# Attention block between two layers: interleaving two chunks' products, splitting O, and moving the first expert matmuls

## The chip, the cores and the metric

The kernel runs as one program on all eight cores of one Trainium2 chip. Each core has five engines with queues of their own that work strictly in order: TensorE (PE, with its weight loads shown as PEld), VectorE (DVE), ScalarE (ACT), GpSimd (POOL) and SyncE (SP, which only issues DMAs here). They are tied together by semaphores that the kernel writes by hand. The metric is the device time of the slowest core, in microseconds (us), as the median of several runs.

## The reference

Four residual blocks, each followed by a layer norm over 128 channels, on 32 batches of 256 tokens. The change lies in the third block and in the first steps of the fourth.

```
x = layernorm(x + scan_block(x))            # L0 attention
x = layernorm(x + channel_mix(x))           # L0 ffn
x = layernorm(x + L1_attn(x))               # third block
x = layernorm(x + moe(x) + shared(x))       # fourth block

L1_attn:  q, k, v = sigmoid(4 * (batchnorm(x @ W.T) - 1))   # statistics over all 8192 tokens
          vv  = v_h.T @ v_h                  # per head, over the 256 tokens of a batch
          out = ((q * k) * scale) @ vv       # per head
          return out @ Wp.T + bp
moe:      32 experts, top 6 of 4 of 8 groups by sigmoid(x @ gate_w.T) + e_bias
          h = relu(x @ up_w)**2, weighted, @ down_w; shared expert of width 256 beside it
```

## The kernel before

The first layer (two blocks) runs on every core over all 32 batches, since the batch norm of the third block needs sums over all tokens: it leaves a Gram matrix `gram` (128 x 129, its last column the sums of the channels). From there on a core works on its own 1024 tokens alone, as two chunks of 512 columns (`c` = 0, 1), each of two batches. `second_layer` holds that part. The order of the work is the order in which each engine's block is written; only the expert blocks follow a small formula (`ups`).

The order of steps, with the lines of the kernel before:

- **Statistics.** PE multiplies the three centred weight matrices with `gram` (L1089). DVE forms the variances from three products with the weights (L1344) and a chain of 128x3 instructions (L1348 to L1357), with a power of -0.5 on POOL (L1288) in the middle. Semaphore `dv` counts these DVE steps.
- **q, k, v.** Meanwhile PE forms the raw q and k of both chunks (L1094). ACT applies six sigmoids (L1226). PE turns v (L1098), DVE copies it (L1361).
- **Products.** PE forms v.T v for each batch (`vv`, L1105), DVE masks the heads (`mask`, L1365), PE multiplies with Wp (`into_out`, L1111), ACT copies the result (`mp`, L1231), and PE multiplies q*k (`both` on DVE, L1372) with it (`attend`, L1117). The result O lies in PSUM bank `OP`.
- **Residual and norm.** DVE adds x and bias in four halves (`add_own`, L1383; a half is two of the eight 128-token tiles), the squares are summed (ACT L1234 for chunk 0, DVE L1400 for chunk 1), then `variance` on DVE (L1389), the root on POOL (L1301), and the scaling (`x3k`, ACT L1237 for chunk 0, DVE L1406 for chunk 1).
- **Turn and split.** PE turns x3 (L1126). ACT copies it out of PSUM twice: in fp32 (`x3T`, shown as x_ch, L1240) for the router's logits, and rounded to fp32r (`xh`, shown as x_hi, L1241). DVE makes the rest (`xl`, shown as x_lo, L1409). The up weights are split in the same way, in eight cuts, by ACT (`up_hi`, L1218) and POOL (`up_lo`, L1281).
- **Router and experts.** PE forms the logits (L1136), ACT the scores (L1244), DVE chooses the experts in a long chain (L869 to L913), which PE turns (L918). An expert block's `up` is three fp32r passes: hi by hi (L1085), lo by hi (L1086), hi by lo (L1148), into one of three PSUM banks `U`; ACT applies relu (L1251), the square goes to ACT (L1257) or POOL (L1307), DVE weighs it (L1426), and PE multiplies down (L1169). 18 blocks for each of the two chunks make 36, and `LEAD` = 24 says how many ups run ahead of the first down. The combine weights also go to memory and come back by ten wide DMAs (L1068).
- `keep_clock` (L92) issues matmuls whose result nobody reads.

Most of the tiles from q to `mp` are slices of one buffer and are all shown as `weights_wide`; all PSUM tiles are shown as `bank`.

Of the kernel before, what the change touches and what calls it, by code (L numbers as in the profile page):

```python
# [9 lines left out]
ALU = mybir.AluOpType  # L10
# [3 lines left out]
P = 128  # L14
# [5 lines left out]
CH = 512  # L20
# [905 lines left out]
def second_layer(nc, t, m, bank, out):  # L926
# [4 lines left out]
    with ExitStack() as ctx:  # L931
# [10 lines left out]
        VT, GM, MP, OP, X3, LG = VP, [GW, ST], VP, QP, KP, QP  # L942
# [19 lines left out]
        LEAD, LAG = 24, 3  # L962
# [42 lines left out]
        DV_END = 12  # L1005
# [5 lines left out]
        WARM3 = 2  # L1011

# [66 lines left out]
        def _(e):  # L1079

            def up_high(g):
                c, j = BLOCKS[g]
                if g == NB:
                    e.wait_ge(s_xh, c + 1)
                e.matmul(U[g % 3][:, :], m["up_hi"][:, j, :], xh[c][:, :], start=True, stop=False, skip_group_check=True)  # L1085
                e.matmul(U[g % 3][:, :], m["up_lo"][:, j, :], xh[c][:, :], start=False, stop=False, skip_group_check=True)  # L1086
# [13 lines left out]
            for c in range(OCH):  # L1100
                e.wait_ge(s_vt, c + 1)
                e.wait_ge(dv, DV_END)
                for b in range(BC):
                    for k in range(2):
                        last = e.matmul(GM[c][:, b * P:(b + 1) * P], vt[c][:, 2 * b + k, :], vt[c][:, 2 * b + k, :],  # L1105
                                        start=(k == 0), stop=(k == 1))
                last.then_inc(vv_mm, 1)
            for c in range(OCH):
# [4 lines left out]
            for c in range(OCH):  # L1113
                e.wait_ge(s_qk, c + 1)
                e.wait_ge(s_mp, c + 1)
                for k in range(TT):
                    last = e.matmul(OP[c][:, k * P:(k + 1) * P], qk[c][:, k * P:(k + 1) * P], mp[c][:, k // 2, :], start=True,  # L1117
                                    stop=True)
                last.then_inc(o_mm, 1)
# [406 lines left out]
```

## Time and profile before

| what | value |
|---|---|
| median of 3 runs | 211.56 us (211.43 to 212.74) |
| profiled execution | 211.27 us, span of the slowest core (core 3) 209.5 us |
| spans of the eight cores | 208.2 to 209.5 us |
| busy, share of that span | PE 93%, DVE 77%, ACT 69%, PEld 69%, POOL 55% |
| mean granted TensorE clock, core 3 | 0.996 of full speed |

The times that follow are of core 3, counted from the start of its span. The second layer begins at 123.0 us there. The span leaves out 1.8 us of the profiled execution's time. The share of PE is no measure of useful work in this stretch, since the `keep_clock` matmuls count as busy.

### The profile page before, as it was taken

What the parts mean: (1) busy time and instruction counts of PE and PEld (TensorE: products, weight loads), DVE (VectorE), ACT (ScalarE), POOL (GpSimd) and SP (SyncE); (2) the same over time, 40 slices, a digit from 0 to 9 for tenths busy, and PEclk for the clock granted to TensorE, in tenths of its full rate; (3) what the DMA queues carried; (4) which work ended last, traced back from release to release, by engine and by line L of the source; (5) the groups of instructions that cost most, each with busy time, mean ns of one, the idle gap of its engine ahead of it and who ended that gap; (6) DMA issues with size and microseconds to landing.
All of it is one profiled execution on the core that took longest, in us unless ns stands there. A gap on an engine that the chain in (4) does not pass through costs nothing. (4 is left out here: it accounts for less than half of the span.)

```text
span 209.5 us, 3985 instructions; the slowest of 8 cores (208.2 to 209.5 us)
## 1 busy us (share of the span) xinstructions
PE 195.4 (93%) x1195; PEld 145.2 (69%) x1195; DVE 162.2 (77%) x455; ACT 144.0 (69%) x431; POOL 115.8 (55%) x149
## 2 busy tenths in 40 slices
PE   7789999998999999999999988999999999999980
PEld 6536767876889988999988855778786454554450
DVE  1079769899998999999889955757996645798844
ACT  3157899877979998999986678678997723330200
POOL 7072234789745596876675438836998131231202
PEclk9999999999999999999999999999999999999998
DMA  4999963430140003200000000000000199998101
GB/s 70 282 301 303 268 249 78 84 64 3 39 104 13 2 0 87 68 3 0 0 2 3 2 0 0 5 2 0 0 0 3 25 175 217 215 217 180 40 14 50
DMA packets 9620, 16.58 MB, mean 79 GB/s; under 512 B 1786, under 2 KB 5854, under 8 KB 8958
## 3 DMA queue, kind: packets, MB, share of 16 engines
q1 hardware_dynamic: 9088, 15.80, 29.9%
q0 software_dynamic: 112, 0.39, 1.2%
q8 instruction: 10, 0.16, 0.3%
q10 hardware_dynamic: 398, 0.12, 0.3%
q14 instruction: 12, 0.10, 0.2%
HBM read 13.69 MB, written 0.66 MB: 68 GB/s over the span
## 5 line engine op out<-in xcount | busy, mean ns | idle before, releaser
L1307 POOL TENSOR_TENSOR relu_sq<-relu 128x512 f32<-128x512 f32 x23 | 24.6, 1089 | 23.6 <-ACT relu L1251 23.5
L1251 ACT ACTIVATE relu<-bank 128x512 f32<-128x512 f32 x36 | 20.6, 597 | 15.3 <-PE bank L1148 15.0
L521 ACT ACTIVATE x_tok<-bank,rstd 128x128 f32<-128x128 f32 x64 | 18.2, 366 | 3.2 <-issue 2.7
L134 POOL TENSOR_TENSOR norm_rstd<-norm_var_eps,norm_power 128x4 f32<-128x4 f32 x16 | 19.2, 1200 | 2.0
L777 POOL TENSOR_SCALAR var_eps<-square_sum 128x4 f32<-128x4 f32 x16 | 3.9, 244 | 29.7 <-ACT square_unused L513 29.7
L384 PE MATMUL bank<-squares,k_sq 128*128 128x128 f32 x128 | 17.9, 283 | 1.4 <-DVE k_sq L671 1.2
L786 POOL TENSOR_TENSOR diff<-x_ch_sb 128x512 f32<-128x512 f32 x16 | 18.3, 1141 | 1.2 <-ACT x_ch_sb L527 1.2
L149 ACT ACTIVATE x_tok<-z,norm_rstd 128x128 f32<-128x128 f32 x54 | 17.3, 402 | 1.9 <-POOL norm_rstd L134 1.9
L780 POOL TENSOR_TENSOR rstd<-var_eps,power 128x4 f32<-128x4 f32 x16 | 17.5, 1092 | 1.3
L404 PEld LDWEIGHTS bank<-x_tok 128*128 128x128 f32 x112 | 14.5, 191 | 5.3 <-issue 5.3
L1085 PE MATMUL bank<-x_hi,up_hi 128*128 128x512 f32 x36 | 17.8, 495 | 0.0
L513 ACT ACTIVATE square_unused<-bank 128x128 bf16<-128x128 f32 x64 | 17.1, 303 | 0.8 <-PE bank L346 0.6
L384 PEld LDWEIGHTS bank<-squares,k_sq 128*128 128x128 f32 x128 | 15.5, 191 | 2.8 <-DVE k_sq L671 2.5
L317 PE MATMUL bank<-wd_centered,x_ch 128*128 128x128 f32 x128 | 17.3, 278 | 0.0
L375 PEld LDWEIGHTS bank<-squares,xr 128*128 128x128 f32 x128 | 15.9, 192 | 1.9 <-issue 1.6
L375 PE MATMUL bank<-squares,xr 128*128 128x128 f32 x128 | 16.9, 275 | 0.0
L317 PEld LDWEIGHTS bank<-wd_centered,x_ch 128*128 128x128 f32 x128 | 15.6, 192 | 1.6 <-issue 0.8
L369 PE MATMUL bank<-xk,squares 128*128 128x512 f32 x32 | 16.4, 595 | 0.0
L513 ACT ACTIVATION_READ_ACCUMULATOR square_unused<-bank 128x1 f32 x64 | 15.1, 236 | 0.0
L663 DVE SCALAR_TENSOR_TENSOR xk<-diff,channel_columns,x_ch_sb 128x512 f32<-128x512 f32 x16 | 11.9, 745 | 3.8 <-POOL diff L786 3.5
L404 PE MATMUL bank<-x_tok 128*128 128x129 f32 x112 | 14.8, 276 | 0.0
L1148 PE MATMUL bank<-x_lo,up_hi 128*128 128x512 f32 x36 | 14.3, 397 | 0.0
(227 smaller groups left out, 500.5 us busy)
## 6 DMA issues: line engine op xcount, KB each, us to landing
weights_wide<-combine_rows SPq DMA_DIRECT2D x10, 512.0 KB, 14.4
x_ch<-in_xT SPq DMA_DIRECT2D x3, 1024.0 KB, 12.7
h_stacked<-h_hi SPq DMA_DIRECT2D x24, 64.0 KB, 2.0
up_raw<-in_up SPq DMA_DIRECT2D x1, 1152.0 KB, 18.2
dn<-in_dn SPq DMA_DIRECT2D x1, 1152.0 KB, 20.0
x_ch<-in_xT SPq DMA_DIRECT2D x2, 512.0 KB, 8.3
h_stacked<-h_lo SPq DMA_DIRECT2D x12, 64.0 KB, 2.0
out<-up_raw SPq DMA_DIRECT2D x4, 128.0 KB, 1.9
```

Source lines behind the costliest of these rows:

```text
L134: pool.tensor_tensor(self.rstd[par][:, :], self.ve[par][:, :], self.power[:, :], ALU.pow).then_inc(self.rstd_done, 1)
L317: last = e.matmul(Y[p][:, k * P:(k + 1) * P], xT[:, c * CH + k * P:c * CH + (k + 1) * P], wd[:, :], start=(k == 0), stop=False, skip_group ...
L375: last = e.matmul(RP[:, k * P:(k + 1) * P], xr[p][:, k * P:(k + 1) * P], sq("W_r"), start=True, stop=True)
L384: last = e.matmul(VP[:, k * P:(k + 1) * P], k2[p][:, k * P:(k + 1) * P], sq("W_v"), start=True, stop=True)
L404: last = e.matmul(GP[:, 0:D + 1], normed(c)[:, k, 0:D], normed(c)[:, k, :], start=(c == 0 and k == 0), stop=(c == NCH - 1 and k == TT - 1) ...
L513: e.activation(junk[:, k, :], Y[p][:, k * P:(k + 1) * P], ACT.Square, accum_out=ss[p][:, k:k + 1]).then_inc(s_ss, 1)
L521: e.activation(x1k[c % 3][:, k, :], Y[p][:, k * P:(k + 1) * P], ACT.Copy, scale=rstd1[p][:, k:k + 1]).then_inc(normed1, 1)
L780: e.tensor_tensor(rstd1[p][:, :], ve1[p][:, :], power[:, :], ALU.pow).then_inc(s_rstd1, 1)
L786: e.tensor_tensor(bv(diff[p][:, :]), x1T[p][:, :, 1:T + 1], x1T[p][:, :, 0:T], ALU.subtract).then_inc(s_diff, 1)
L1085: e.matmul(U[g % 3][:, :], m["up_hi"][:, j, :], xh[c][:, :], start=True, stop=False, skip_group_check=True)
L1251: e.activation(r[g % NR][:, :], U[g % 3][:, :], ACT.Relu).then_inc(s_r, 1)
L1307: e.tensor_tensor(h2[g % NH][:, :], r[g % NR][:, :], r[g % NR][:, :], ALU.mult).then_inc(s_h2, 1)
```

## The change

It touches `second_layer` alone.

- The Gram products are split: first three matmuls with the one column of sums, into `ST`, then three with the other 128 columns, each into a bank and with a semaphore count of its own. The raw k matmuls come behind both raw q matmuls and wait until DVE has read the last of those banks (`PRODUCTS` = 6 steps of `dv`).
- The products of the two chunks are interleaved on PE, O goes into four banks in halves with a semaphore count each, and `add_own` waits for its half.
- Two fp32 filler matmuls become one, eight fillers between the transposes become four, and the two fillers at the logits go.
- ACT copies `xh` of chunk 0 first, then waits for `xl` before it makes `x3T` of chunk 0; for chunk 1 it keeps `x3T` first.
- PE runs up(0) ahead of the logits of chunk 0, and up(1) between the transposes and the logits of chunk 1. The weights of the shared expert, which up(0) and up(1) use, become cut 0, so that the cuts are waited for one by one. `LEAD` becomes 26.
- POOL adds the bias first, splits one cut, waits for both `both` steps, splits two more, takes the roots, waits for x3 of chunk 1, and splits the other five.

```
-        LEAD, LAG = 24, 3
+        LEAD, LAG = 26, 3
-        VT, GM, MP, OP, X3, LG = VP, [GW, ST], VP, QP, KP, QP
+        VT, GM, MP, X3, LG = VP, [GW, ST], VP, KP, QP
+        OP, WG = [QP[0], GW, QP[1], ST], [GW, KP[0], KP[1]]
-        NW, HI_EARLY, LO_EARLY = 8, 5, 2
+        NW, HI_EARLY, LO_EARLY = 8, 5, 3
-        cut = lambda n, j: m[n][:, :, :].rearrange("p a b -> p (a b)")[:, j * WW:(j + 1) * WW]
+        cut = lambda n, i: m[n][:, :, :].rearrange("p a b -> p (a b)")[:, (i - 1) % NW * WW:((i - 1) % NW + 1) * WW]
+        cuts_for = lambda j: 1 if j * P // WW == NW - 1 else min(NW, (j * P + P - 1) // WW + 2)
...
             for b in range(3):
-                last = e.matmul(ST[:, b * (P + 1):(b + 1) * (P + 1)], m["wct"][:, b, :], m["gram"][:, :], start=(b == 0),
-                                stop=True, skip_group_check=True)
+                last = e.matmul(ST[:, b:b + 1], m["wct"][:, b, :], m["gram"][:, P:P + 1], start=(b == 0), stop=True,
+                                skip_group_check=True)
             last.then_inc(sums_mm, 1)
-            for c in range(OCH):
-                for w, bank in (("Wq", QP), ("Wk", KP)):
+            for b in range(3):
+                e.matmul(WG[b][:, 0:P], m["wct"][:, b, :], m["gram"][:, 0:P], start=True, stop=True).then_inc(sums_mm, 1)
+            for w, bank in (("Wq", QP), ("Wk", KP)):
+                for c in range(OCH):
+                    if w == "Wk":
+                        e.wait_ge(dv, PRODUCTS)
...
+            e.wait_ge(dv, DV_END)
+            vv(0, 0)
+            vv(0, 1)
+            vv(1, 0)
+            into_out(0)
+            vv(1, 1)
+            attend(0)
+            attend(1)
+            into_out(1)
+            attend(2)
+            attend(3)
+            e.wait_ge(w_hi, HI_EARLY)
+            keep_clock(e, sq("ident"), m["x2T"][:, 0:CH], VP[1], 1)
+            turn_x3(0, True)
+            up(0)
+            logits(0)
+            turn_x3(1, False)
+            up(1)
+            logits(1)
...
+            e.wait_ge(x3_turned, 1)
+            turned_high(0)
+            e.wait_ge(s_xl, 1)
+            turned_out(0)
+            e.wait_ge(x3_turned, 2)
+            turned_out(1)
+            turned_high(1)
...
+            weights_low(0)
+            e.wait_ge(s_qk, OCH)
+            for j in range(1, LO_EARLY):
                 weights_low(j)
             for n in range(NHALF):
                 c, _, ts = half(n)
                 e.wait_ge(s_ve, n + 1)
                 e.tensor_tensor(rstd[c][:, ts], ve[c][:, ts], power[:, 0:HT], ALU.pow).then_inc(s_rstd, 1)
+            e.wait_ge(normed3[1], TT)
+            for j in range(LO_EARLY, NW):
+                weights_low(j)
...
-                e.wait_ge(o_mm, c + 1)
-                e.tensor_tensor(z[c][:, ts, :], tv(OP[c][:, :])[:, ts, :], m["tok"][:, c * TT:(c + 1) * TT, 0:D][:, ts, :],
+                e.wait_ge(o_mm, n + 1)
+                e.tensor_tensor(z[c][:, ts, :], tv(OP[n][:, :])[:, ts, :], m["tok"][:, c * TT:(c + 1) * TT, 0:D][:, ts, :],
```

**PE at the products.** Bank7 and bank5 take v.T v of chunk 0 and 1, bank0 and bank1 the product with Wp, bank6 and bank2 O. Before, from the second chunk's v.T v on:

```order
L1105 MATMUL bank5<-weights_wide 128x128 [waits bn_step,v_tok_done]
L1105 MATMUL bank5<-weights_wide 128x128 x3
L1111 MATMUL bank0<-wp_centered,weights_wide 128x128 [waits vvm_done]
L1111 MATMUL bank0<-wp_centered,weights_wide 128x128
L1111 MATMUL bank1<-wp_centered,weights_wide 128x128 [waits vvm_done]
L1111 MATMUL bank1<-wp_centered,weights_wide 128x128
L1117 MATMUL bank6<-weights_wide 128x128 [waits mp_done,qk_done]
L1117 MATMUL bank6<-weights_wide 128x128 x3
L1117 MATMUL bank2<-weights_wide 128x128 [waits mp_done,qk_done]
L1117 MATMUL bank2<-weights_wide 128x128 x3
```

Both products with Wp stood ahead of both chunks' O. The same place after the change, where L1110 is v.T v, L1118 the product with Wp and L1126 O:

```order
L1110 MATMUL bank5<-weights_wide 128x128 [waits v_tok_done]
L1110 MATMUL bank5<-weights_wide 128x128
L1118 MATMUL bank0<-wp_centered,weights_wide 128x128 [waits vvm_done]
L1118 MATMUL bank0<-wp_centered,weights_wide 128x128
L1110 MATMUL bank5<-weights_wide 128x128 [waits v_tok_done]
L1110 MATMUL bank5<-weights_wide 128x128
L1126 MATMUL bank6<-weights_wide 128x128 [waits mp_done,qk_done]
L1126 MATMUL bank6<-weights_wide 128x128
L1126 MATMUL bank7<-weights_wide 128x128 [waits mp_done,qk_done]
L1126 MATMUL bank7<-weights_wide 128x128
L1118 MATMUL bank1<-wp_centered,weights_wide 128x128 [waits vvm_done]
L1118 MATMUL bank1<-wp_centered,weights_wide 128x128
```

Chunk 0's O moved ahead of chunk 1's product with Wp, and half of chunk 1's v.T v moved behind chunk 0's product with Wp.

**PE at the logits.** Bank3 and bank4 take the turned x3 of chunk 0 and 1, bank6 and bank2 the logits. Before, from the last transpose on:

```order
L1126 MATMUL bank4<-squares,weights_wide 128x128 [waits normed3_1]
L92 MATMUL bank1<-up_hi 128x512
L1136 MATMUL bank6<-gate_T,x3_ch0 128x32 [waits x3_copied]
L1136 MATMUL bank6<-gate_T,x3_ch0 128x32 x3
L1085 MATMUL bank0<-x3_hi0,up_hi 128x512 [waits x3_hi_done,weights_lo]
L1086 MATMUL bank0<-x3_hi0,up_lo 128x512
L92 MATMUL bank1<-up_hi 128x512
L1136 MATMUL bank2<-gate_T,x3_ch1 128x32 [waits x3_copied]
L1136 MATMUL bank2<-gate_T,x3_ch1 128x32 x3
L1148 MATMUL bank0<-x3_lo0,up_hi 128x512 [waits x3_lo_done,weights_lo]
```

After the change, from the last transpose of chunk 0 on:

```order
L1135 MATMUL bank3<-squares,weights_wide 128x128 [waits normed3_0]
L1086 MATMUL bank0<-x3_hi0,up_hi 128x512 [waits weights_hi,x3_hi_done]
L1089 MATMUL bank0<-x3_hi0,up_lo 128x512 [waits weights_lo]
L1150 MATMUL bank0<-x3_lo0,up_hi 128x512 [waits x3_lo_done]
L1141 MATMUL bank6<-gate_T,x3_ch0 128x32 [waits x3_copied]
L1141 MATMUL bank6<-gate_T,x3_ch0 128x32 x3
L1135 MATMUL bank4<-squares,weights_wide 128x128 [waits normed3_1] x4
L1086 MATMUL bank1<-x3_hi0,up_hi 128x512 [waits weights_hi]
L1089 MATMUL bank1<-x3_hi0,up_lo 128x512 [waits weights_lo]
L1150 MATMUL bank1<-x3_lo0,up_hi 128x512
L1141 MATMUL bank2<-gate_T,x3_ch1 128x32 [waits x3_copied]
L1141 MATMUL bank2<-gate_T,x3_ch1 128x32 x3
```

The transposes of chunk 1 moved from in front of chunk 0's logits to behind them, and the rest of up(0) and all of up(1) moved ahead of chunk 1's logits.

**ACT behind the transposes.** Before:

```order
L1240 ACTIVATE x3_ch0<-bank3 128x512 [waits x3_turned]
L1241 ACTIVATE x3_hi0<-bank3 128x512
L1240 ACTIVATE x3_ch1<-bank4 128x512 [waits x3_turned]
L1241 ACTIVATE x3_hi1<-bank4 128x512
L1244 ACTIVATE scores<-bank6 128x128 [waits logits_mm]
L1244 ACTIVATE scores<-bank2 128x128 [waits logits_mm]
L1251 ACTIVATE relu0<-bank0 128x512 [waits up_mm]
```

After the change:

```order
L1265 ACTIVATE x3_hi0<-bank3 128x512 [waits x3_turned]
L1262 ACTIVATE x3_ch0<-bank3 128x512 [waits x3_lo_done]
L1262 ACTIVATE x3_ch1<-bank4 128x512 [waits x3_turned]
L1265 ACTIVATE x3_hi1<-bank4 128x512
L1276 ACTIVATE scores<-bank6 128x128 [waits logits_mm]
L1276 ACTIVATE scores<-bank2 128x128 [waits logits_mm]
L1283 ACTIVATE relu0<-bank0 128x512 [waits up_mm]
```

The fp32 copy of chunk 0 moved behind its rounded copy and now waits for DVE's `xl`; the scores still stand ahead of the first relu. DVE's own order of steps (`both`, `mask`, `add_own`, `variance`, `x3k`, `xl`) has not moved.

## Rows read from the trace of the kernel before

**Rows 1.** Engines by stretch: busy us (and instructions), granted clock, DMA.

```profile
core 3: us, PE busy (x) PEld busy (x) DVE busy (x) ACT busy (x) POOL busy (x), PEclk, DMA share, GB/s
0.00:10.00 10.00, 7.56 (x33) 5.56 (x34) 1.03 (x12) 2.44 (x6) 4.59 (x11) 1.00 0.72 165
...
139.00:143.00 4.00, 4.00 (x28) 3.57 (x28) 1.94 (x4) 2.34 (x6) 0.00 (x0) 1.00 0.00 0
143.00:160.00 17.00, 17.00 (x74) 13.59 (x73) 16.23 (x67) 16.79 (x34) 16.59 (x16) 1.00 0.00 0
...
205.00:209.00 4.00, 0.00 (x0) 0.00 (x0) 1.57 (x6) 0.00 (x0) 0.81 (x2) 0.85 0.22 66
```

**Rows 2.** Chain that ended last: start us, us, engine, tile, line.

```profile
132.73 2.02 PE bank L1117 x16
...
142.38 0.23 PE bank L1085
...
159.84 1.72 PE bank L1169 x4
161.55 0.46 PE bank L918 x8
```

**Rows 3.** ACT by time, 131 to 145 us.

```profile
131.02 1.13 ACT L1218 ACTIVATE up_hi<-up_raw 128x288 fp32r<-128x288 f32 x3
132.20 0.83 ACT L1231 ACTIVATE weights_wide<-bank 128x256 f32<-128x256 f32 x2
134.43 0.31 ACT L1234 ACTIVATE square_unused<-weights_wide 128x128 bf16<-128x128 f32 x1 [1.39 <-DVE weights_wide L1383]
...
138.07 0.60 ACT L1240 ACTIVATE x_ch<-bank 128x512 f32<-128x512 f32 x1 [0.47 <-PE bank L1126]
138.56 0.59 ACT L1241 ACTIVATE x_hi<-bank 128x512 fp32r<-128x512 f32 x1
...
142.10 0.28 ACT L1244 ACTIVATE scores<-bank 128x128 f32<-128x128 f32 x1 [1.31 <-PE bank L1136]
142.42 1.99 ACT L1251 ACTIVATE relu<-bank 128x512 f32<-128x512 f32 x3
```

**Rows 4.** DVE by time: 129 to 143 us, the router's last step, block 30's weighing.

```profile
129.92 1.15 DVE L1372 TENSOR_TENSOR weights_wide<-weights_wide 128x512 f32<-128x512 f32 x1
...
133.97 1.32 DVE L1383 TENSOR_TENSOR weights_wide<-bank,x_own_tok 128x256 f32<-128x256 f32 x3 [1.31 <-PE bank L1117]
135.20 0.16 DVE L1389 TENSOR_SCALAR var_eps<-square_sum 128x2 f32<-128x2 f32 x1
...
138.30 0.48 DVE L1406 TENSOR_SCALAR weights_wide<-weights_wide,rstd 128x128 f32<-128x128 f32 x2 [0.18 <-POOL rstd L1301]
139.19 0.69 DVE L1409 TENSOR_TENSOR x_lo<-bank,x_hi 128x512 fp32r<-128x512 f32 x1 [0.40 <-ACT x_hi L1241]
...
159.85 1.01 DVE L913 CAST combine_parts<-combine_rest 128x256 bf16<-128x256 f32 x1
...
195.51 0.68 DVE L1426 TENSOR_TENSOR x_own_tok<-weights_wide,relu_sq 128x512 f32<-128x512 f32 x1
```

**Rows 5.** POOL by time, 123 to 146 us.

```profile
132.07 2.75 POOL L1281 TENSOR_TENSOR up_lo<-up_raw,up_hi 128x288 fp32r<-128x288 f32 x3
...
143.09 1.17 POOL L1307 TENSOR_TENSOR relu_sq<-relu 128x512 f32<-128x512 f32 x1 [4.82 <-ACT relu L1251]
```

**Rows 6.** PE by time, at three places.

```profile
8.72 0.64 PE L303 MATMUL bank<-x_ch,w_delta_b 128*32 128x256 f32 x8 [1.25 <-DMA x_ch<-in_xT]
...
127.86 1.32 PE L1098 MATMUL bank<-squares,weights_wide 128*128 128x128 f32 x8 [0.45 <-ACT weights_wide L1226]
...
139.50 0.97 PE L1136 MATMUL bank<-gate_T,x_ch 128*128 128x32 f32 x8
```

**Rows 7.** Ten wide DMAs: issue us, and us to landing.

```profile
L1068 SPq DMA_DIRECT2D weights_wide<-combine_rows x10: 599/701/1976, 165.7 to 173.8; - x10
...
DMA to landing us min/median/max: 6.5/14.4/20.5
```

More of the change, by code:

```diff
@@ L1099, in _, with vv, into_out @@
                 last.then_inc(v_turned, 1)
-            for c in range(OCH):
+            def vv(c, b):
                 e.wait_ge(s_vt, c + 1)
[L1102 to L1108, printed above, removed]
+                for k in range(2):
+                    last = e.matmul(GM[c][:, b * P:(b + 1) * P], vt[c][:, 2 * b + k, :], vt[c][:, 2 * b + k, :],
+                                    start=(k == 0), stop=(k == 1))
+                if b == BC - 1:
+                    last.then_inc(vv_mm, 1)
+            def into_out(c):
                 e.wait_ge(s_vvm, c + 1)
@@ L1112, in _, with attend, turn_x3 @@
                 last.then_inc(m_mm, 1)
-            for c in range(OCH):
+            def attend(n):
+                c = n // OCH
                 e.wait_ge(s_qk, c + 1)
                 e.wait_ge(s_mp, c + 1)
-                for k in range(TT):
-                    last = e.matmul(OP[c][:, k * P:(k + 1) * P], qk[c][:, k * P:(k + 1) * P], mp[c][:, k // 2, :], start=True,
-                                    stop=True)
-                last.then_inc(o_mm, 1)
-            keep_clock(e, sq("ident"), m["x2T"][:, 0:CH], VP[0], WARM3)
-            e.wait_ge(w_hi, HI_EARLY)
-            for c in range(OCH):
-                for k in range(TT):
-                    keep_clock(e, m["up_hi"][:, 0, :], m["up_hi"][:, 0:TT, :].rearrange("p a c -> p (a c)"), VP[1], 1)
+                for k in half(n)[1]:
+                    last = e.matmul(OP[n][:, k * P:(k + 1) * P], qk[c][:, k * P:(k + 1) * P], mp[c][:, k // 2, :],
+                                    start=True, stop=True)
+                last.then_inc(o_mm, 1)
+            def turn_x3(c, fill):
+                for k in range(TT):
+                    if fill:
+                        keep_clock(e, m["up_hi"][:, 0, :], m["up_hi"][:, 0:TT, :].rearrange("p a c -> p (a c)"), VP[1], 1)
                     e.wait_ge(normed3[c], k + 1)
@@ L1127, in _, with logits @@
                 last.then_inc(x3_turned, 1)
-            for c in range(OCH):
-                if c:
-                    e.wait_ge(w_lo, NW)
-                    e.wait_ge(s_xh, 1)
-                    up_high(0)
-                keep_clock(e, m["up_hi"][:, 0, :], m["up_hi"][:, 0:TT, :].rearrange("p a c -> p (a c)"), VP[1], 1)
+            def logits(c):
                 e.wait_ge(s_x3, c + 1)
@@ L1140, in up @@
                 c, j = BLOCKS[g]
-                if c == 0:
-                    e.wait_ge(w_lo, (j * P + P - 1) // WW + 1)
-                if g > 0:
-                    need(e, s_r, g - 2)
-                    up_high(g)
+                need(e, s_r, g - 2)
+                up_high(g)
                 if g % NB == 0:
@@ L1283, in _ @@
             e.memset(power[:, :], -0.5).then_inc(power_set, 1)
-            for j in range(LO_EARLY):
-                weights_low(j)
             e.wait_ge(power_set, 1)
@@ L1289, in _ @@
             e.wait_ge(dv, DV_END)
-            for j in range(LO_EARLY, HI_EARLY):
-                weights_low(j)
             for c in range(OCH):
@@ L1295, in _ @@
                                 ALU.add).then_inc(own_ready, 1)
-            for j in range(HI_EARLY, NW):
+            weights_low(0)
+            e.wait_ge(s_qk, OCH)
+            for j in range(1, LO_EARLY):
                 weights_low(j)
```

34 lines of the change are left out of this document (20 added, 14 removed).

## The prediction

> **What bounds the kernel now.** I read the engines by stretch first, then the chain of waits, then each engine by time. From 139 to 160 us PE counts as busy all the time, at a granted clock of 1.00 [rows 1]. But the chain splits that time in two. From 142.38 us on it is PE alone, up after up: to 159.84 us it runs 25 ups of three passes each, 17.46 / 25 = 0.70 us an up, 0.23 us a pass; then two downs, and at 161.55 us the turn of the router's result [rows 2]. From there to the end PE stays the bound. Ahead of 142.38 us PE is fed step by step: it waits for ACT at the transposes of v, DVE waits for PE at O, ACT waits for PE at the copies [rows 3, 4, 6], and filler matmuls stand in the holes. So the gap ends where PE can run ups without waiting, and what counts is the useful PE work done by then. I take up(3) as the mark, the fourth up: before, it begins at 142.38 + 2 x 0.70 = 143.78 us (142.38 is the start of up(1)). Wherever it begins in the changed kernel, the end moves with it, provided PE then runs on without waits.
>
> **The change part by part.**
>
> **Statistics, q, k, v.** Three more matmuls are six more passes on PE. No row shows a pass of one column; a pass of 32 columns takes 0.97 / 8 = 0.12 us and one of 128 columns 2.02 / 16 = 0.13 [rows 2, 6], so the six cost between nothing and 0.8 us. Their first cover is the 0.45 us that PE idles ahead of the transposes of v, for ACT's sigmoid [rows 6]. What may be left over, 0.35 us, falls into the path v, vv, mask, Wp. That path ends at the copy `mp` of chunk 0, and ACT is held there by three cuts of `up_hi` until 131.02 + 1.13 = 132.15 us; `mp` starts at 132.20 [rows 3]. The new wait of k for DVE's products holds back only the transposes of v behind it on PE. I take 0, so `mp` of chunk 0 ends at 132.59 and O begins at 132.73 as before [rows 2, 3]; the ends are 0 and +0.3.
>
> **GpSimd's parts.** The q*k product of chunk 0 took 1.15 us where the same shape from the same buffer takes 0.68 [rows 4]; POOL was working beside it. In the changed kernel POOL is idle at most of that time, so up to 0.47 us is saved on DVE here. It only lengthens DVE's idle time, because O waits for `mp` on ACT, not for q*k. I count 0. The Trainium skill, "SBUF — State Buffer", section "Who interferes with whom", says that a VectorE instruction with two inputs in SBUF and a GpSimd instruction that reads SBUF exclude each other, and that the second one stands still until the first ends; the 1.15 against 0.68 us agrees. By that rule alone one would book the 0.47 us as a gain; the order of waits here turns it into idle time.
> POOL's last five cuts wait for x3 of chunk 1, at about 139.6 us, and cost 2.75 / 3 = 0.92 us each at most [rows 5], so they end by 144.2. The up that needs the first of them is up(6), far behind, and POOL's first square (143.09 before) [rows 5] can't begin before the first relu, which comes at 144.4 to 145.0 below. Cost 0. Queued behind the other new wait of POOL (both q*k products) are two cuts and the roots: about 133.3 + 2 x 0.92 = 135.1 us, ahead of the first `variance`. Cost 0.
>
> **O in halves, chunk 0 first.** This is where I see the first loss. PE does eight passes of O for chunk 0 from 132.73 to about 133.7, and only then the product with Wp of chunk 1: four passes and their drain, 0.6 us, to 134.3. ACT copies it (`mp`, 0.4 us, half of the 0.83 for two) to 134.75; with the 0.14 us from the end of `mp` to O that the rows show (132.59 to 132.73), O of chunk 1 begins at 134.88. Before, DVE's `add_own` began 1.24 us after O did, behind eight passes (132.73, 133.97) [rows 2, 4]; behind four it is 1.24 - 4 x 0.11 = 0.8. So `add_own`(2) begins at 135.67. It was the third of the three in 133.97 + 1.32, beginning at about 134.86. That is 0.8 us later. `add_own`(0) does come earlier by about 0.45 us, but its successor on the path, `variance`(0), stands behind `add_own`(2) in DVE's order, which has not changed; and ACT's squares stand behind `mp` of chunk 1. So `variance`(0) moves from 135.20 to 136.0 [rows 4], and the roots, both `x3k`, and the end of the norm (138.30 + 0.48 = 138.78) [rows 4] move by the same 0.8, to 139.58. The transposes of chunk 0 were done when ACT began at 138.07 [rows 3]; now 138.87.
>
> **Copies and transposes.** From here in order, with durations from rows 3, 4 and 6 and 0.04 us a hand-over. `xh` of chunk 0: 138.87 to 139.46. `xl`: DVE is busy with x3 of chunk 1 until 139.58, then 0.69, to 140.27. up(0) ends with it, in PE time that is free. `x3T` of chunk 0 now waits for `xl`: 140.31 to 140.91. Logits of chunk 0: 140.95 to 141.92. The four transposes of chunk 1, which before ran beside all this, stand behind them on PE: to 142.4. `x3T` of chunk 1: 142.45 to 143.05, with up(1) on PE beside it. Logits of chunk 1: 143.1 to 144.07. Scores: 144.1 to 144.4, against 142.10 to 142.38 before [rows 3]. The first relu stands behind both scores on ACT: 144.4 to 145.0, against 142.42.
>
> **The sum.** up(3) needs the first PSUM bank back, so the first relu: it starts at 145.05, and its first pass takes 0.1 us more than in a running row, 145.15. Against 143.78 that is **+1.4 us**. Fillers that go (two passes of 0.43 and six of 0.23 us) give nothing, since PE waits at every step of this chain.
> What is late next: 25 ups and two downs from 145.15 end at 164.3. The router's chain took from 142.38 to 159.85 + 1.01 = 160.86, 18.5 us [rows 3, 4]; from 144.4 it ends at 162.9, ahead of PE. With 24 ups of lead it would have been a tie at 162.9, so the two more ups of lead cover this delay and gain nothing beyond. The wide DMAs follow the turn, 2.75 us later than before; the last landed by 173.8 + 20.5 = 194.3 [rows 7], now 197.05, and DVE weighs block 30, the first to need it, at 195.51 + 1.4 = 196.9 [rows 4]. It waits 0.15 us, several blocks ahead of PE, so 0.
> The profiled execution took 211.27 us, so 212.7 for one like it; against the median of the runs, 211.56, it is 211.56 + 1.4 = **213.0 us**. The bounds of the unknown costs are +0.9 (the copies' hand-overs at nothing, and O of chunk 1 0.3 earlier) and +1.9 (the six passes uncovered, +0.3, and hand-overs twice as long).
>
> **The rivals.**
> *Fillers were on the path (faster).* PE counts as busy for 4.00 of 4.00 us [rows 1], and a reader may take it as the bound of the gap too. Then what counts is PE time: 2 x 0.43 + 6 x 0.23 = 2.2 us of fillers go, up to 0.8 us of new passes come, and the kernel gains 1.5 us: 210.1. It decides at the transposes: if PE reaches them later than x3 is there, the fillers cost time. For it: the rows show no idle time of PE there. Against it: ACT and DVE wait for each other in every step that I listed. Chance 0.10.
> *ACT sets the pace of the ups.* ACT is busy 16.79 of 17 us [rows 1], and its first relu moves from 142.42 to 144.4. If it can't catch up, the whole 2.0 us stays: 213.55. Against it: three relus in 1.99 us [rows 3] include waits for PE. Chance 0.12.
> *The clock falls.* With fewer fillers PE stands still several times between 134 and 145 us, up to 0.9 us at once by the times above. The granted clock was 1.00 over the first 10 us, with a wait of 1.25 us in them [rows 1, 6], and fell only behind PE's last instruction (0.85 over 205 to 209) [rows 1]. If it fell to its lower level of 1.2 GHz for the first three ups, each would take 1.4 instead of 0.7 us: 213.0 + 2.1 = 215.1. Chance 0.07. The Trainium skill, "TensorE: Matmul & The Clock Gate", section "A second HAM failure mode: psum-queue depth-cycling", says that many short idle times of PE between groups of matmuls can make its clock fall and rise again and again; by it this rival would be the likelier one, and the rows of the first stage are what I hold against it.
> *It doesn't reach the end, or reaches it late.* If the router's result or the wide DMAs come another 1 us late, their cover of 1.4 us and 0.15 us is used up and PE waits behind the turn: about 214. Chance 0.05.
>
> **How the numbers follow.** My forecast, 213.0, has 0.62, and 0.04 are left for what I don't see. The range for 8 in 10 takes in the forecast with its bounds (212.4 to 213.5), ACT's pace, part of the late router, and half of the way down to the fillers' rival, in case some of them were on the path: 210.8 to 214.4. A measurement of this kernel can tell about 1% from no change, 2.1 us, so faster means below 209.45 and slower above 213.68. Faster: a part of the first rival, 0.04. Slower: the clock 0.07, the late router 0.04, the upper edge of the forecast and of ACT's pace 0.08, together 0.19. Within 1%: 0.77.
>
> **What would show it.** In the changed profile: `add_own` of chunk 0 earlier than 133.97, but the first `variance` later than 135.20; `x3T` of chunk 0 beginning only behind `xl`; the scores of chunk 1 at about 144 and not 142.1; PE standing still for some 0.4 us ahead of the fourth up; the ups then at 0.70 us; the router's last step ahead of the downs. I am wrong if the first `variance` comes by 135.2, if the scores come by 142.5, or if the granted clock in 135 to 146 us is below 1.00.

## The result: slower by more than the forecast

The changed kernel took 216.02 us (median of 4 runs, 215.39 to 217.23) beside 212.15 us (4 runs, 211.43 to 213.56) before: ratio 1.0169, 95% interval 1.0119 to 1.0220. The forecast was 213.0 us, its range ended at 214.4. Ratios here and below leave out executions in which one die ran longer at a lower clock or whose time lay over 1.5% above the fastest of their kernel; medians take in all, and the counts of records further down all but two executions of before near 243.5 us. The profiled execution took 217.23 us. First its cores, the span and the mean granted clock of each:

```profile
core 0: 213.2 us, clock 0.977
core 1: 210.0 us, clock 0.993
core 2: 210.4 us, clock 0.993
core 3: 215.4 us, clock 0.969
...
core 5: 213.4 us, clock 0.977
core 6: 209.5 us, clock 0.995
core 7: 213.3 us, clock 0.983
```

Before, all eight lay within 208.2 to 209.5 us. Now cores 1, 2, 4 and 6 are 1.0 to 1.8 us longer than before, and the other four 4.1 to 5.9 us, at a lower clock. Core 1 and core 0 by stretch, same columns as [rows 1]:

```profile
core 1: us, PE busy (x) PEld busy (x) DVE busy (x) ACT busy (x) POOL busy (x), PEclk, DMA share, GB/s
...
135.00:139.00 4.00, 2.96 (x13) 1.47 (x11) 3.07 (x17) 1.99 (x6) 3.37 (x5) 1.00 0.03 8
139.00:142.00 3.00, 2.87 (x18) 2.09 (x18) 0.00 (x0) 1.36 (x3) 3.00 (x5) 1.00 0.00 0
142.00:149.00 7.00, 6.92 (x33) 5.48 (x34) 6.17 (x17) 6.49 (x15) 5.37 (x7) 1.00 0.00 0
...
core 0: us, PE busy (x) PEld busy (x) DVE busy (x) ACT busy (x) POOL busy (x), PEclk, DMA share, GB/s
...
139.00:142.00 3.00, 2.67 (x16) 1.92 (x16) 0.88 (x3) 0.75 (x2) 2.68 (x4) 0.97 0.01 3
142.00:149.00 7.00, 7.00 (x23) 5.80 (x22) 4.14 (x7) 4.24 (x10) 3.77 (x5) 0.52 0.00 0
149.00:160.00 11.00, 11.00 (x49) 8.91 (x48) 10.44 (x59) 10.89 (x21) 10.17 (x10) 1.00 0.00 0
```

Before, PE counted as busy without a break from 139 us on [rows 1]; now it stands still for 1.04 us in 135 to 139 us and again for 0.13 us. On core 0 the clock is 0.52 of full speed in 142 to 149 us, the 1.2 GHz level, and PE runs 23 matmuls where core 1 runs 33. The record of the clock has core 0 at 0.50 from 141.8 to 148.7 us, core 5 from 142.1 to 148.9, core 3 from 126.9 to 130.3. It also has falls in the first layer, whose code is the same: core 3 from 17.6 to 24.5 us, core 7 from 18.1 to 21.6. Ahead of 206 us there is no other fall. Core 3, which set the time of this execution, did not fall where cores 0 and 5 did: its fall in the second layer began 0.9 us behind its first Gram matmul, ahead of the idle time that the new order opened, and no other profile has one there. In the four executions together 12 of 32 records of a core's run have a mean clock below 0.980.

So the steps are compared on cores whose clock did not fall. The table gives the median over those cores, in us behind the core's first Gram matmul (122.55 us before, 122.14 now).

| step | before | changed | difference | forecast |
|---|---|---|---|---|
| `mask` of chunk 0 starts | 7.92 | 7.49 | -0.43 | |
| `mp` of chunk 0 starts | 9.13 | 8.81 | -0.33 | 0 |
| `mp` of chunk 1 starts | 9.58 | 10.96 | +1.38 | |
| first `variance` | 12.13 | 12.62 | +0.49 | +0.8 |
| `x3T` of chunk 0 | 15.00 | 16.81 | +1.82 | +2.2 |
| `x3T` of chunk 1 | 16.38 | 19.05 | +2.66 | |
| second scores end | 19.30 | 21.09 | +1.80 | +2.0 |
| up(3) | 20.53 | 21.63 | +1.10 | +1.4 |
| up(25) | 35.89 | 37.07 | +1.18 | +1.4 |
| router's last step ends | 37.78 | 41.07 | +3.29 | +2.0 |
| last stage (`down_last`) | 78.02 | 79.48 | +1.46 | +1.4 |

The rows of core 1 behind it (first Gram matmul at 122.16 us), DVE first, in the form of [rows 4]:

```profile
128.86 0.77 DVE L1406 TENSOR_TENSOR weights_wide<-weights_wide 128x512 f32<-128x512 f32 x1
129.65 0.42 DVE L1399 SCALAR_TENSOR_TENSOR weights_wide<-bank,squares 128x256 f32<-128x256 f32 x1
...
132.29 0.87 DVE L1417 TENSOR_TENSOR weights_wide<-bank,x_own_tok 128x256 f32<-128x256 f32 x2
134.43 0.42 DVE L1417 TENSOR_TENSOR weights_wide<-bank,x_own_tok 128x256 f32<-128x256 f32 x1 [1.27 <-PE bank L1126]
134.78 0.16 DVE L1423 TENSOR_SCALAR var_eps<-square_sum 128x2 f32<-128x2 f32 x1
...
137.81 0.48 DVE L1440 TENSOR_SCALAR weights_wide<-weights_wide,rstd 128x128 f32<-128x128 f32 x2 [0.18 <-POOL rstd L1331]
...
143.95 1.13 DVE L875 TENSOR_TENSOR pair_sum<-biased 128x128 f32<-128x128 f32 x1
```

`add_own` of both halves of chunk 0 is done at 133.16; `variance`(0) waits behind `add_own`(2), and that waits 1.27 us for O of chunk 1. ACT, as in [rows 3]:

```profile
130.96 0.40 ACT L1254 ACTIVATE weights_wide<-bank 128x256 f32<-128x256 f32 x1
133.12 0.38 ACT L1254 ACTIVATE weights_wide<-bank 128x256 f32<-128x256 f32 x1 [1.76 <-PE bank L1118]
...
137.62 0.60 ACT L1265 ACTIVATE x_hi<-bank 128x512 fp32r<-128x512 f32 x1 [0.50 <-PE bank L1135]
138.97 0.60 ACT L1262 ACTIVATE x_ch<-bank 128x512 f32<-128x512 f32 x1 [0.76 <-DVE x_lo L1443]
141.21 0.60 ACT L1262 ACTIVATE x_ch<-bank 128x512 f32<-128x512 f32 x1 [1.64 <-PE bank L1135]
...
142.97 0.28 ACT L1276 ACTIVATE scores<-bank 128x128 f32<-128x128 f32 x1 [0.51 <-PE bank L1141]
143.15 1.57 ACT L1283 ACTIVATE relu<-bank 128x512 f32<-128x512 f32 x3
```

ACT waits ahead of the rounded copy of chunk 0, of both fp32 copies and of the second scores, 1.64 us for chunk 1's transposes alone. PE (matmul rows as in [rows 6]):

```profile
133.64 1.13 PE L1126 MATMUL bank<-weights_wide 128*128 128x128 f32 x8 [0.56 <-ACT weights_wide L1254]
...
138.26 0.50 PE L1086 MATMUL bank<-x_hi,up_hi 128*128 128x512 f32 x1 [0.69 <-ACT x_hi L1265]
...
139.62 1.08 PE L1141 MATMUL bank<-gate_T,x_ch 128*128 128x32 f32 x8
140.54 0.64 PE L1135 MATMUL bank<-squares,weights_wide 128*128 128x128 f32 x4
```

The transposes of chunk 1, whose x3 was ready at 138.29 (137.81 + 0.48 in DVE's rows), stand behind the logits of chunk 0 until 140.54. Further on, the router's last step and the turn of its result on PE:

```profile
162.21 1.01 DVE L913 CAST combine_parts<-combine_rest 128x256 bf16<-128x256 f32 x1
163.28 0.65 PE L918 MATMUL bank<-identity_bf,combine_parts 128*96 128x128 bf16 x8
```

### The profile page after: what moved, and what is told of

Its sections match the earlier page's. It is cut to its first block and busy times, and to the rows that moved or that the text cites. A ratio compares the mean times of both kernels' runs of the same rounds, so it can differ in the third digit from the quotient of the medians.

```text
span 215.4 us, 3980 instructions; the slowest of 8 cores (209.5 to 215.4 us)
## 1 busy us (share of the span) xinstructions
PE 200.0 (93%) x1193; PEld 147.1 (68%) x1193; DVE 162.2 (75%) x455; ACT 143.1 (66%) x431; POOL 113.9 (53%) x149
## 5 line engine op out<-in xcount | busy, mean ns | idle before, releaser
L521 ACT ACTIVATE x_tok<-bank,rstd 128x128 f32<-128x128 f32 x64 | 18.1, 366 | 1.2 <-issue 1.2
L149 ACT ACTIVATE x_tok<-z,norm_rstd 128x128 f32<-128x128 f32 x54 | 17.3, 401 | 1.9 <-POOL norm_rstd L134 1.9
L384 PE MATMUL bank<-squares,k_sq 128*128 128x128 f32 x128 | 17.8, 282 | 0.7 <-DVE k_sq L671 0.6
L1086 PE MATMUL bank<-x_hi,up_hi 128*128 128x512 f32 x36 | 17.4, 482 | 0.8 <-ACT x_hi L1265 0.7
L317 PE MATMUL bank<-wd_centered,x_ch 128*128 128x128 f32 x128 | 17.3, 278 | 0.3 <-POOL wd_centered L802 0.3
L780 POOL TENSOR_TENSOR rstd<-var_eps,power 128x4 f32<-128x4 f32 x16 | 16.5, 1030 | 1.3
```

The lines of the kernel that those rows point to most:

```text
L317: last = e.matmul(Y[p][:, k * P:(k + 1) * P], xT[:, c * CH + k * P:c * CH + (k + 1) * P], wd[:, :], start=(k == 0), stop=False, skip_group ...
L384: last = e.matmul(VP[:, k * P:(k + 1) * P], k2[p][:, k * P:(k + 1) * P], sq("W_v"), start=True, stop=True)
L521: e.activation(x1k[c % 3][:, k, :], Y[p][:, k * P:(k + 1) * P], ACT.Copy, scale=rstd1[p][:, k:k + 1]).then_inc(normed1, 1)
```

## The experiments

Eleven runs, one of them (5) of the changed kernel itself: 1 to 4 on one chip, 5 to 11 on another, each beside the kernel before. The table gives the differences to before, on cores whose clock did not fall; the router's length, from the end of the second scores to its last step; the time with its ratio; and in how many records of a core's run the mean clock was below 0.980. That takes about 8.5 us at half speed (0.02 x 213 / 0.5), wherever they lie: mostly a fall of 6.8 us and the stretch of up to about 4 us at half speed that ends every span. A record does not tell where in the program its core fell; only a profile does.

| kernel | `variance`(0) | scores | up(3) | router | last stage | time, ratio (95%) | below 0.980 |
|---|---|---|---|---|---|---|---|
| before | 12.13 | 19.30 | 20.53 | 18.5 | 78.02 | 213.07; 213.29; 212.55 | 2 of 232; 11 of 272; 3 of 168 |
| 1 fillers | +0.49 | +1.80 | +1.11 | 20.0 | +1.49 | 215.17, 1.0122 (1.0076 to 1.0167) | 1 of 48 |
| 2 before, fewer fillers | 0.00 | -0.70 | -0.71 | 18.5 | -0.70 | 212.18, 0.9970 (0.9937 to 1.0002) | 0 of 96 |
| 3 pairs | -0.75 | +0.59 | -0.10 | 20.0 | +0.26 | 214.56, 1.0045 (1.0008 to 1.0082) | 2 of 96 |
| 4 transposes | +0.49 | +0.46 | +0.46 | 19.5 | +0.45 | 213.75, 1.0043 (1.0008 to 1.0079) | 0 of 96 |
| 5 changed again | +0.48 | +1.79 | +1.10 | 20.0 | +1.47 | 215.44, 1.0090 (1.0056 to 1.0124) | 24 of 104 |
| 6 both orders | -0.75 | -0.76 | -0.77 | 19.5 | -0.75 | 212.84, 0.9977 (0.9940 to 1.0014) | 4 of 96 |
| 7 old tail | -0.75 | -1.46 | -1.46 | 20.6 | -1.21 | 211.53, 0.9950 (0.9917 to 0.9983) | 4 of 96 |
| 8 late fillers | +0.49 | +1.80 | +1.11 | 20.0 | +1.48 | 215.01, 1.0071 (1.0029 to 1.0112) | 0 of 96 |
| 9 low parts | -0.72 | -1.44 | -1.44 | 18.5 | -1.46 | 211.97, 0.9896 (0.9839 to 0.9954) | 1 of 48 |
| 10 pairs, no fillers | -0.75 | +0.59 | -0.11 | 20.0 | +0.26 | 214.77, 1.0062 (1.0015 to 1.0109) | 21 of 96 |
| 11 LEAD 24 | -0.74 | -1.45 | -1.45 | 18.5 | -1.47 | 211.50, 0.9922 (0.9880 to 0.9964) | 2 of 96 |

**1. Fillers into the changed kernel.** `FILL` stands for the `keep_clock` call on `up_hi`, with its bank and count; they come to seven matmuls, where the expectation counts six. The wait for `w_hi` moves ahead of the products.

```
+            FILL(KP[0], 2)
             attend(2)
             attend(3)
             keep_clock(e, sq("ident"), m["x2T"][:, 0:CH], VP[1], 1)
+            FILL(VP[1], 1)
             turn_x3(0, True)
+            FILL(VP[1], 2)
             up(0)
+            FILL(VP[1], 1)
             logits(0)
...
+                if g == 3:
+                    FILL(GW, 1)
                 need(e, s_r, g - 2)
```

> The changed kernel with six filler matmuls (two ahead of the last two O halves, one more ahead of the first transposes, two behind them, one ahead of the first logits, one ahead of up(3)), each put where the trace of the changed kernel shows TensorE idle for 0.3 to 0.7 us, so that no step of the path should move. Theory A (the clock): the change took eight fillers and opened idle time, the granted clock fell to 0.50 in the second layer on three of eight cores and the slowest core lost about 3 us by it; with the fillers back no core falls between 127 and 150 us and the time is that of before plus the 1.4 us that the order costs: 213.0 to 213.8 beside 212.1. Rival B (the falls are chance, as those of the first layer, whose code did not change): they stay at the same rate, 215 to 216.5. The first variance stays at 12.6 us and the first last-stage down at 79.5 us behind the first Gram matmul under both.

No step moved by more than 0.03 us, and the profile has no fall in the second layer. But the time missed A's 213.0 to 213.8 and lies in B's range: before itself took 213.07 on this chip, and in the profile two cores fell in the first layer (17.0 to 23.9 us, 17.4 to 20.9) and set the slowest span, 213.1 us. To judge the fillers, the changed kernel had to run on the same chip as they (5, 8).

**2. The kernel before with fewer fillers.**

```
-        WARM3 = 2
+        WARM3 = 1
...
-                    keep_clock(e, m["up_hi"][:, 0, :], ..., VP[1], 1)
+                    if c == 0:
+                        keep_clock(e, m["up_hi"][:, 0, :], ..., VP[1], 1)
                     e.wait_ge(normed3[c], k + 1)
...
-                keep_clock(e, m["up_hi"][:, 0, :], ..., VP[1], 1)
                 e.wait_ge(s_x3, c + 1)
```

> The kernel before, in its own order, with the fillers alone cut down as in the change: one filler instead of two behind O, none at the second chunk's transposes, none ahead of the logits. Theory A (the clock): some cores fall to 0.50 between 130 and 150 us and the slowest core loses up to 3 us: 213 to 215.5. Rival B (chance, or the order itself): no fall that before does not show, 211.7 to 212.7, and the last stage starts within 0.2 us of before. A miss of A here would say that the idle time of the new order, not the missing fillers, is what the clock answers to.

Theory A missed: no core's mean is below 0.980. So fewer fillers alone do not bring the clock down: from 13 to 17 us behind the first Gram matmul PE stands still for 0.71 us here and for 1.03 us in the changed kernel. B held for the clock and the time and missed the steps: everything from the second logits on comes 0.70 us earlier. In the old order the fillers did cost time on the path: each stood in PE's row ahead of a transpose or of the logits, which then began 0.48 us (chunk 0) and 0.70 us (chunk 1) later.

**3. Products in pairs**, with the fillers of 1 (those ahead of `attend`(2) left out):

```
             vv(1, 0)
-            into_out(0)
             vv(1, 1)
+            into_out(0)
+            into_out(1)
             attend(0)
             attend(1)
-            into_out(1)
```

> The changed kernel with the fillers of the first experiment and the products back in pairs (all four vv, then both into_out, then the four O halves). Theory A (chunk 0 first costs by chunk 1: the second mp comes 1.4 us later, the DVE's third residual add waits for it and the first variance waits behind that add): the second mp comes back by 1.0 to 1.4 us, the first variance moves from 12.6 to 11.6 to 12.0 us behind the first Gram matmul, and all later steps follow by 0.6 to 1.0: 212.2 to 212.9. Rival C (the variance only follows the first halves of O and the squares, which now come 0.3 us later): variance and end stay within 0.3 us of the kernel with fillers alone.

A holds for the steps, which moved further than it said: `mp` of chunk 1 is back by 1.35 us, `variance`(0) by 1.24, up(3) by 1.21. The first variance, in DVE's rows of core 2 (first Gram matmul at 122.45 us):

```profile
132.60 1.32 DVE L1422 TENSOR_TENSOR weights_wide<-bank,x_own_tok 128x256 f32<-128x256 f32 x3 [0.74 <-PE bank L1126]
133.83 0.16 DVE L1428 TENSOR_SCALAR var_eps<-square_sum 128x2 f32<-128x2 f32 x1
```

Three `add_own` run in a row again, as in [rows 4], but begin 0.75 us earlier: 0.31 of that is the earlier `mp` of chunk 0, which leaves 0.44 for the halves once chunk 1 is not held up (four passes of O at 0.11 us). The time, 214.56, missed its range. In the profile single cores fell in the first layer (18.4 to 21.8 us and 17.8 to 21.2); whether that explains the median is not shown.

**4. Transposes of chunk 1 ahead**, with all fillers of 1:

```
             turn_x3(0, True)
             FILL(VP[1], 2)
+            turn_x3(1, False)
             up(0)
             FILL(VP[1], 1)
             logits(0)
-            turn_x3(1, False)
-            up(1)
             logits(1)
+            up(1)
```

> The changed kernel with the fillers of the first experiment and chunk 1's four transposes ahead of up(0) and both logits ahead of up(1). Theory A (the loss behind the statistics is that chunk 1's transposes wait in TensorE's row for logits(0), which wait for the fp32 copy that now comes last): the second fp32 copy moves from 19.05 to 17.3 to 17.6 us behind the first Gram matmul, the second scores from 21.1 to 19.0 to 19.5, up(3) from 21.6 to 19.9 to 20.4, and the last stage by 1.2 to 1.7 us: 211.5 to 212.4. Rival D (the fp32 copy behind the high and low parts is itself the loss, or GpSimd's low parts or the relus set up(3)): up(3) gains less than 0.5 us and the time stays within 0.5 us of the kernel with fillers alone.

`x3T` of chunk 1 came at 17.31 (A: 17.3 to 17.6). Behind it A had the direction right and the size too large: the scores at 19.75, 1.34 us earlier than in 1, up(3) at 20.99, 0.65 us earlier, since the first relu still stands behind both scores, and the last stage 1.04 us earlier; the time, 213.75, is above A's 212.4. Rival D, less than 0.5 us, falls.

**5. The changed kernel again**, no edit.

> The changed kernel itself, once more, beside the kernels with fillers. Theory A (idle time without fillers lets the granted clock fall in the second layer): on this chip too the falls come back: in a fifth to a half of the records of a core's run the mean clock is below 0.980, where the changed kernel with six more fillers had one in 48 and the kernel before two in 232; 215 to 217. Rival B (the chip on which the change was first timed fell by itself): a share as with the fillers and 214.5 to 215.2.

A holds: 24 of 104, beside 11 of 272 before on the same chip. The profile has cores 5 and 6 at 0.50 from 141.3 to 148.2 us and from 141.0 to 147.8. With 13 runs beside 35 the ratio is 1.0090: the loss is nearer to 2 us than to the 3.9 of the first comparison.

**8. Four of the seven fillers**, the three ahead of `attend`(2) and ahead of the first transposes left out.

> The changed kernel with four of the six fillers: two behind the first transposes, one ahead of the first logits, one ahead of up(3); none ahead of them. It tells which of the idle time lets the clock fall. Theory A1 (the stretch just ahead of the fall, 135 to 142 us, decides): falls as rare as with all six. Rival A2 (the idle time between the products, 131 to 135 us, counts as well): falls on some cores, a share of means below 0.980 between a tenth and that of the changed kernel. No step of the path moves: last stage 1.4 to 1.5 us later than before on cores whose clock did not fall.

A1 holds: 0 of 96, beside 24 of 104 of 5 on the same chip, with the same steps within 0.02 us. So the fillers behind the first transposes, ahead of the first logits and ahead of up(3) keep the clock up there. It does not mean that no core falls: counted by span, 2.4 us or more above the median of the undisturbed cores of the kernel's profile, it is 10 of 96 records here, 24 of 272 of before and 32 of 104 in 5, and the profile of 8 has falls in the first layer alone. What that is worth: the mean core span fell from 211.34 to 210.73 us, the time from 215.44 to 215.01. A likely reason for so little is that the slowest of eight cores often has a fall in the first layer anyway, as in this profile.

**10. Pairs without added fillers**: the edit of 3 alone.

> The third experiment without the added fillers: the products in pairs, so that TensorE's idle time between them is that of before, and behind the statistics the order and the few fillers of the change. Theory A1 (the idle time at the transposes and the first logits lets the clock fall): falls at 139 to 146 us come at a rate like the changed kernel's (24 of 104 means of a core's run below 0.980), time 214.5 to 216.5. Rival A2 (both idle stretches are needed): falls as rare as with fillers, time 213 to 214.5. The steps are those of the third experiment: first variance at 11.4 us, last stage 0.2 to 0.3 us later than before on cores whose clock did not fall.

A1 holds: 21 of 96, where 3, with fillers, had 2 of 96 (on the other chip); by span it is 24 and 10 of 96. The idle time that the new order of the products opened is not needed for the fall. Core 1, by stretch:

```profile
131.00:135.00 4.00, 3.93 (x32) 3.52 (x31) 2.75 (x8) 2.99 (x13) 1.56 (x3) 1.00 0.00 0
135.00:139.00 4.00, 2.97 (x13) 1.46 (x11) 3.06 (x17) 2.27 (x8) 3.36 (x5) 1.00 0.04 8
139.00:142.00 3.00, 2.87 (x15) 2.46 (x16) 0.00 (x0) 0.90 (x2) 3.00 (x5) 0.75 0.00 0
142.00:149.00 7.00, 7.00 (x25) 5.78 (x24) 4.79 (x7) 4.75 (x11) 3.44 (x4) 0.62 0.00 0
```

The clock falls (0.75, then 0.62) right behind the stretch in which PE stood still, and is back while the ups run without waits.

**6. Both orders**, 3 and 4 in one kernel.

> Both orders of the third and the fourth experiment at once, with the fillers behind and ahead of the transposes. Theory A (two losses in a row, which add up): first variance 11.4 us behind the first Gram matmul, second scores end at 18.4 to 18.8 (before 19.3, changed 21.1), up(3) at 19.7 to 20.0, last stage 0.6 to 0.9 us earlier than before; undisturbed cores near 208.1, time 212.0 to 212.7 beside 212.9 of before. Rival D (one of the two hides the other, or the router on VectorE, beside GpSimd's squares, ends last and gives it all back): up(3) earlier by less than 0.3 us than before, or the last stage no earlier than before.

The two losses add up: 1.24 + 1.04 us of 3 and 4 against 2.24 us here (from +1.49 to -0.75). The time, 212.84, is 0.1 us above A's range and not measurably below before.

**7. The old tail**: the front of 3, and behind the statistics the old order with the change's few fillers.

```
             turn_x3(0, True)
-            up(0)
-            logits(0)
             turn_x3(1, False)
-            up(1)
+            logits(0)
+            up_high(0)
             logits(1)
+            up_last(0)
+            up(1)
...
-            turned_high(0)
-            e.wait_ge(s_xl, 1)
             turned_out(0)
+            turned_high(0)
```

> What the change does ahead of the statistics (O in halves, the split of the Gram products) with the products in pairs, and behind them the order of before: fp32 copy first, both sets of transposes, logits(0), up(0)'s first two passes, logits(1); fillers as few as in the change. Theory A: the gain of the halves (first variance 0.75 us earlier) and the 0.70 us that the fillers of before cost on the path add up: second scores end at 17.7 to 18.1, up(3) at 18.9 to 19.3, last stage 1.2 to 1.6 us earlier than before, undisturbed cores near 207.4, time 211.2 to 212.0; the clock does not fall in the second layer, since TensorE's idle stretches are shorter than in the change. Rival D (the router or GpSimd takes back what is won ahead of it): up(3) as told, the last stage less than 0.8 us earlier.

A holds, and it beats both kernels: its ratio to before has an interval that ends at 0.9983, and the changed kernel took 215.44 us on this chip. The scores come 1.46 us earlier: 0.75 ahead of the statistics, as in 3, and 0.70 of the fillers, as in 2. But 0.28 us of that are lost at the turn, since the router took 20.6 us. DVE on core 2:

```profile
140.56 0.78 DVE L874 TENSOR_TENSOR pair_max<-biased 128x128 f32<-128x128 f32 x1
141.27 1.12 DVE L875 TENSOR_TENSOR pair_sum<-biased 128x128 f32<-128x128 f32 x1
142.43 0.94 DVE L876 TENSOR_TENSOR sum_across<-pair_max 128x64 f32<-128x64 f32 x1
143.29 1.08 DVE L877 TENSOR_TENSOR sum_within<-pair_sum 128x64 f32<-128x64 f32 x1
```

**9. Low parts ahead**, on top of 7:

```
-        NW, HI_EARLY, LO_EARLY = 8, 5, 3
+        NW, HI_EARLY, LO_EARLY = 8, 5, 5
...
             e.memset(power[:, :], -0.5).then_inc(power_set, 1)
+            for j in range(2):
+                weights_low(j)
...
-            weights_low(0)
+            weights_low(2)
             e.wait_ge(s_qk, OCH)
-            for j in range(1, LO_EARLY):
+            for j in range(3, LO_EARLY):
```

> The seventh experiment's kernel with two of GpSimd's low parts back ahead of the statistics, as before, and four of the six that the change has behind the roots taken ahead of them, so that three run late. In that experiment the late low parts ran into the router's first steps and GpSimd's first squares into the next (pair_max 0.78 us, pair_sum 1.12 us, sum_within 1.08 us; before 0.29, 0.28 and 0.21), the router took 20.6 us instead of 18.5 and the last stage won 1.2 us of the 1.5 that up(25) had won. Theory A (the move of GpSimd's parts lengthens the router): the router takes 18.3 to 19.2 us, and the last stage starts 1.4 to 1.6 us earlier than before, time 210.9 to 211.7. Rival E (the router's length is set by the squares alone, wherever the low parts run): it stays at 19.8 to 20.8 us and the last stage stays 1.2 us earlier.

A holds for the router, 18.5 us, and the last stage; the time (6 runs) is 0.3 us above A's range. Its ratio is the lowest of all, but the two medians give 0.9973 (211.97 / 212.55), so a gain over 7 in time is not settled. The same DVE steps on its core 2:

```profile
140.79 0.29 DVE L874 TENSOR_TENSOR pair_max<-biased 128x128 f32<-128x128 f32 x1
141.00 0.29 DVE L875 TENSOR_TENSOR pair_sum<-biased 128x128 f32<-128x128 f32 x1
141.32 0.95 DVE L876 TENSOR_TENSOR sum_across<-pair_max 128x64 f32<-128x64 f32 x1
142.19 0.21 DVE L877 TENSOR_TENSOR sum_within<-pair_sum 128x64 f32<-128x64 f32 x1
```

Here GpSimd's first square begins 0.01 us behind `pair_sum` and the next one 0.21 us behind the start of `sum_within`; in 7 they began 0.11 and 0.04 us ahead, and DVE's steps ended just behind GpSimd's (142.39 behind 142.25, 144.37 behind 144.29). The Trainium skill, "SBUF — State Buffer", section "Who interferes with whom", says that the order of issue decides which of the two stands still; the 0.29 against 1.12 us agrees.

**11. LEAD back to 24**, on top of 9.

> The ninth experiment's kernel with LEAD back at 24, two ups fewer ahead of the router's turn. Theory A (two ups more cover the router): TensorE comes to the turn 1.4 us earlier and waits there for the router, so that the last stage starts 0.5 to 1.4 us later than in the ninth, depending on the router's length. Rival F (the two ups only change places with the first downs): the last stage within 0.2 us of the ninth.

Rival F: the last stage within 0.01 us. With a router of 18.5 us the two more ups of lead cover nothing.

## Why the prediction was wrong

- **The clock**, the step that failed for the time. The forecast let PE stand still several times between 134 and 145 us and booked nothing for it: the rival stood at 0.07, because the clock had stayed at 1.00 in the first stage with a wait of 1.25 us in it. That row was from another stretch, and it was read in one execution that had no fall ahead of its end. In the change the granted clock was 0.50 for 6.8 us, from 142 us on, on two cores of the profile (and on core 3 earlier, from a cause that stays open), and 24 of 104 records later had a mean below 0.980; 8 and 10 show that the idle time from the first transposes to the first ups lets it fall, on some cores and not on others. The rival's place was right (the first ups) and its price, 2.1 us, too small for a core that falls: core 0 took 3.2 us more than core 1. The rule of the Trainium skill that was cited with it ("TensorE: Matmul & The Clock Gate", section "A second HAM failure mode: psum-queue depth-cycling") did bear on this change; the trace differs in that cores 0 and 5 fell once each and then stayed at 1.00 until 210 us. Of the three signs of being wrong this one came, the clock below 1.00 in 135 to 146 us.
- **The level it was added to.** 211.56 us was the median of three runs. With more runs the kernel before takes 212.15 to 213.29, since one record of a core in five has a mean clock below 0.990, and a core between 0.980 and 0.990 takes about 2 us longer than the others (1.7 to 2.1 us in the medians of the three series).
- **How the miss divides.** Of the 3.0 us between 213.0 and 216.02, 0.6 is the level and 0.1 the steps. The other 2.4 can only be put beside the falls of the clock (12 of 32 records below 0.980), and how much of them the change caused is open, as the slowest core of the profile fell elsewhere. With more runs (5) the ratio is 1.0090 instead of 1.0169, with an interval that takes in the forecast's 1.0066 (1.4 us on 211.56), and the falls that 8 takes away are worth 0.4 us of the time and 0.6 us of the mean span. Why the first comparison, of 4 runs each, read larger was not settled.
- **The sum of the steps**: forecast +1.4, measured +1.46 to +1.49. That it fits is luck, since it came from errors that cancel. Up(25) was later by 1.18; another 0.28 came from the router, which took 20.0 us instead of 18.5: the turn begins 0.06 us behind its end, so PE waited for it and the cover of 1.4 us was gone (7 loses the same 0.28 us, 9 wins it back with a router of 18.5). That the router would keep its length was taken from [rows 3, 4].
- **Statistics and GpSimd at 0**: wrong by -0.33 us. What would be saved at q*k of chunk 0 (up to 0.47 us; it took 1.15 us in [rows 4] and 0.77 now) was called idle time, because O waits for `mp`. But `mask`(0) stands behind q*k in DVE's own order and came 0.43 us earlier, and with it the product that `mp` copies. It took a second gain to bring `mp` forward by 0.33: ACT's three cuts ahead of it came 0.15 us earlier too, and `mp` now starts right behind the last of them. This is read from the rows; no run tests it.
- **O in halves, chunk 0 first**: the mechanism held (3: 1.24 us), and without that 0.33 its +0.8 is right (0.49 + 0.33 = 0.82).
- **Copies and transposes**: the order of waits held at every place; the loss of 1.04 us is shown by 4. The scores' +2.0 was +1.80, mostly the same 0.33. ACT did not set the pace of the ups: up(25) was later by 1.18 us where up(3) was later by 1.10.
- **"Fillers that go give nothing"**: true of the new order (1 and 8: 0.03 us), false of the old one, where they cost 0.70 us (2). The rival that put the fillers on the path had half of its 1.5 us; the new order lost it again.

## What to carry to other kernels

When a step that is off the path gets faster, look at what stands behind it on its own engine before booking zero. When fillers are taken out, price the clock from the stretch that they stood in, and the fillers' own time from what stands behind them in PE's row; the two have to be measured apart, on many runs. And with eight cores the time is that of the unluckiest one, so compare step by step on cores whose clock did not fall, and use the time only with an interval.

## What the runs showed of the hardware

- The clock falls on some cores and not on others with the same code and the same idle time. In the changed kernel PE stood still for 1.02 to 1.04 us from 13 to 17 us behind the first Gram matmul on cores 0 and 5, which fell, and on cores 1, 2, 4, 6 and 7, which did not fall there. In the first layer, whose code is the same in all kernels, 11 of the 12 profiles behind the first have such a fall, nearly always at 17 to 24 us, for 3.4 to 6.9 us. The profile of before had none, but 44 of 232, 53 of 272 and 35 of 168 of its records have a mean below 0.990; where in the program those fell is not known.
- Whether GpSimd's square began 0.14 us ahead of DVE's `pair_sum` (changed kernel) or 0.01 us behind it (before, 2, 9) went with 1.13 or 0.28 us for that step, on every core whose clock did not fall. The square waits for the first relu, which began 0.14 us ahead of the router's first DVE step in the changed kernel and together with it before. No run moves this alone.
